# A decoder block's experts: scalings for copies, grouped optional pairs, a separate last block, and weight loads on another queue

**Profile.** How to read it: one execution, slowest core, us unless ns; L and a number is a source line. 1 busy time by engine, 2 the same in 40 slices (tenths; PEclk the granted TensorE clock), 3 DMA queues, 4 the chain that set the end, 5 groups by cost and what they waited for, 6 DMA issues and landing times.

```text
span 697.6 us, 13958 instructions
## 1 busy us (share of the span) xinstructions
PE 585.8 (84%) x3500; PEld 454.1 (65%) x3501; DVE 499.6 (72%) x1330; ACT 245.6 (35%) x471; POOL 283.9 (41%) x205
## 2 busy tenths in 40 slices
PE   6999899797797685378699798999989989899940
PEld 2444469585375564357587687887878878788740
DVE  2466688765758869767967949868687688887724
ACT  3555530013767542123124232232422423322204
POOL 7000020011545466566515618448382284741122
PEclk9999999999999986568899999999999999999985
DMA  8999409004000062222382864838668458444327
GB/s 272 330 335 336 130 1 242 0 1 181 2 1 31 1 229 104 74 95 72 82 243 61 204 151 120 218 69 206 156 157 204 90 129 214 82 92 91 69 24 240
DMA packets 75896, 93.19 MB, mean 134 GB/s; under 512 B 15824, under 2 KB 70992, under 8 KB 73040
## 3 DMA queue, kind: packets, MB, share of 16 engines
q1 hardware_dynamic: 63808, 78.81, 39.3%
q0 software_dynamic: 6864, 9.11, 7.4%
q10 hardware_dynamic: 5184, 4.79, 3.1%
HBM read 42.67 MB, written 31.67 MB: 107 GB/s over the span
## 4 chain that ended last, share of the span: by engine, by line
PE 51%; DVE 23%; issue 8%; ACT 6%; DMA 5%; ACTq 3%; POOL 2%; another core or an unknown queue 1%; SPq 0%; DVEq 0%; POOLq 0%
PE bank L2300 18%; PE bank L2312 10%; PE bank L1870 7%; DVE kept L1778 5%; PE bank L2029 4%; DVE region L1325 2%; DVE region L1323 2%; DMA region<-slots 1%; DVE small L1342 1%; DMA total<-region,rid 1%; PE bank L1879 1%; PE bank L1886 1%; DMA xcol<-xcol 1%; PE bank L2197 1%; ACT region L1198 1%
## 5 line engine op out<-in xcount | busy, mean ns | idle before, releaser
L2300 PE MATMUL bank<-experts_w,experts_x 128*128 (+1 forms) x864 | 219.4, 404 | 20.3 <-DVE xcol L1783 13.5
L2300 PEld LDWEIGHTS bank<-experts_w,experts_x 128*128 128x128 f32 x864 | 159.8, 191 | 56.8 <-issue 23.3
L899 POOL DMA_INDIRECT total<-region,rid x36 | 55.7, 1547 | 157.8 <-DVE region L1807 142.9
L2312 PEld LDWEIGHTS bank<-experts_w 128*128 128x128 f32 x840 | 105.7, 192 | 10.4 <-issue 7.9
L2312 PE MATMUL bank<-experts_w 128*128 x840 | 107.9, 285 | 5.2 <-DVE region L1807 4.8
L1150 ACT ACTIVATE region<-bank 128x512 f32<-128x512 f32 x72 | 42.5, 600 | 118.0 <-PE bank L2300 115.0
L1156 ACT CAST experts_w<-bank 128x512 fp32r<-128x512 f32 x70 | 40.0, 589 | 110.1 <-DVE bank L1792 106.2
L1783 DVE TENSOR_TENSOR xcol<-region,bank 128x512 f32<-128x512 f32 x72 | 49.1, 682 | 31.5 <-ACT region L1150 31.4
L770 POOL TENSOR_TENSOR small<-small 128x4 f32<-128x4 f32 (+5 forms) x19 | 25.0, 1319 | 103.5 <-DVE small L1334 84.3
L1870 PE MATMUL bank<-xcol,region 128*128 128x512 f32 x128 | 57.6, 607 | 7.5 <-DMA xcol<-in_xT 5.9
L879 POOL TENSOR_TENSOR experts_w<-wstage,experts_w 128x2048 f32 x12 | 55.0, 4603 | 12.6 <-ACT experts_w L1165 12.6
(11 more groups left out here) (359 smaller groups left out, 902.5 us busy)
## 6 DMA issues: line engine op xcount, KB each, us to landing
wstage<-in_w_exp SPq DMA_DIRECT2D x18, 1024.0 KB
xcol<-xcol SPq DMA_DIRECT2D x140, 128.0 KB
slots<-padrow SPq DMA_DIRECT2D x8, 2210.0 KB, 19.8
wstage<-in_w_exp SPq DMA_DIRECT2D x2, 3072.0 KB, 11.7
region<-slots ACTq DMA_DIRECT2D x36, 130.0 KB
xcol<-in_xT SPq DMA_DIRECT2D x4, 512.0 KB, 6.7
xtok<-in_x SPq DMA_DIRECT2D x1, 2048.0 KB, 13.1
region<-in_ctxT SPq DMA_DIRECT2D x1, 2048.0 KB, 8.2
```

The costliest lines, as they stand in the source:

```text
L899: pool.indirect_dma_start(out=total, out_offset=bass.IndirectOffsetOnAxis(ap=rid[:, s:s + 1], axis=0), in_=yout[:, s], in_offset=None, com ...
L2300: mm = pe.matmul(bank[2 * u + m][:, :], (xTh, xTl)[a][:, s, k, :], moving(off, w, m * KD * F + k * F + u * HALF, HALF), start=(k == 0 and ...
L2312: mm = pe.matmul(bank[6][:, 0:D], (high, low)[a][:, u, c, :], moving(off, w, 2 * KD * F + (4 * u + c) * D, D), start=(u == 0 and c == 0 an ...
```

**Old kernel.**

| what | value |
|---|---|
| time, median of 3 runs (lowest to highest) | 701.4 us (699.05 to 702.24) |
| the profiled execution: time, span | 699.11 us, 697.6 us |
| busy: PE, DVE, ACT, POOL | 585.8, 499.6, 245.6, 283.9 us |
| up products, line 2300: 864 matmuls | 219.4 us busy |
| down products, line 2312: 840 matmuls | 107.9 us busy |
| chain that ended last, by engine | PE 51%, DVE 23%, issue 8%, ACT 6%, DMA 5% |
| slice loads of the weights, SyncE's queue | 18 of 1024 KB |

**Reference program.**

```python
logits = x @ gate_w
mult, sel = _sparse_mixer_routing(logits)          # two experts per token, two weights
w = jnp.sum(mult[:, :, None] * (sel[:, :, None] == jnp.arange(E)[None, None, :]), axis=1)
h = jax.nn.silu(jnp.einsum('th,ehf->etf', x, w1)) * jnp.einsum('th,ehf->etf', x, w3)
out = jnp.einsum('etf,efh,te->th', h, w2, w)
x = _layernorm(x + out)
```

**Patch.** Four things change. `keep_meta` writes its two columns by two scalings by 1.0 in place of one copy. The optional pairs are tested in groups of two, so that a group that isn't needed is skipped at once. The last block's middle is copied to `hend` by ScalarE from `hmid` (VectorE multiplied it a second time before), with semaphores of its own, and its down product goes to bank 1 in place of bank 6. The loads of the weights' slices ahead (`load_ahead` with its helpers) move from SyncE's queue, where they followed each block's regrouping, to ScalarE's, between the high parts and the split of the weights; the first expert's three slices stay on SyncE.

```diff
         def all_pairs(eng, pair):
             more = eng.value_load(tab_n[0:1, 3:4], min_val=0, max_val=NB // 2 - SURE)
-            with eng.Fori(0, NB // 2 - SURE) as it:
-                with eng.If(more - it > 0):
-                    pair(it + 2)
+            with eng.Fori(0, (NB // 2 - SURE) // 2) as group:
+                with eng.If(more - group * 2 > 0):
+                    with eng.Fori(0, 2) as it:
+                        with eng.If(more - group * 2 - it > 0):
+                            pair(group * 2 + it + 2)
             with eng.Fori(0, SURE - 2) as it:
                 pair(it + (more + 2))
...
             def pair(p):              # SyncE
                 regroup(2 * p - 1, 1)
-                load_ahead(2 * p - 1)
                 regroup(2 * p, 0)
-                load_ahead(2 * p)
...
                     for u in range(2):        # ScalarE
                         high_turned(g - 1, u)
+                    if not isinstance(g, int) or g >= 2:
+                        load_ahead(g)
                     high_up(g)
...
             for u in range(2):
-                act.wait_ge(turned, 2 * last + (u + 1))
+                act.wait_ge(mid_done, 2 * last + (u + 1))
+                act.copy(hend[:, u].rearrange("p (c a r) -> p c a r", a=NC, r=CH),
+                         hmid[:, 1, :, 4 * u:4 * u + 4].rearrange("p a c r -> p c a r")).then_inc(hend_done, 1)
+            for u in range(2):
+                act.wait_ge(end_turned, u + 1)
                 act.copy(endTh[:, u], bank[2 * u][:, :].rearrange("p (c t) -> p c t", t=P)).then_inc(hTh_done, 1)
...
-                dve.tensor_copy(kept[:, s], meta[:, s, 3:5]).then_inc(meta_kept, 1)
+                dve.tensor_scalar(kept[:, s, 0:1], meta[:, s, 3:4], 1.0, None, ALU.mult)
+                dve.tensor_scalar(kept[:, s, 1:2], meta[:, s, 4:5], 1.0, None, ALU.mult).then_inc(meta_kept, 1)
...
-            for u in range(2):
-                dve.tensor_tensor(hend[:, u], gsil[:, u], bank[2 * u + 1][:, :], ALU.mult).then_inc(mid_done, 1)
             keep_meta(last, 1)
             for u in range(2):
                 low_turned(last, u, bank[2 * u], endTh, endTl)
             weigh(last - 1, 0)
-            weigh(last, 1)
+            weigh(last, 1, 1)
...
-                down(last, u, off, endTh, endTl)
+                down(last, u, off, endTh, endTl, 1)
```

More of the change, by code:

```diff
@@ L452, in decoder_kernel @@
         xg_loaded = [sem(f"xg{s}_loaded") for s in range(2)]
-        meta_kept = sem("meta_kept")
+        meta_kept, hend_done, end_turned = sem("meta_kept"), sem("hend_done"), sem("end_turned")
         grouped = [sem(f"h{s}_grouped") for s in range(2)]
@@ L583, in load_down @@
                 sp.dma_start(wstage[:, ACT_PART:], w_exp[bass.ds(e, 1)].squeeze(0)[:, ACT_PART:]).then_inc(w_down_loaded, 16)
[L585 to L603, removed]
             sp.wait_ge(y_sent[1], 16)
@@ L615, in _ @@
                 load_down(expert_of(2))
-            load_ahead(2)
             def pair(p):
                 regroup(2 * p - 1, 1)
-                load_ahead(2 * p - 1)
                 regroup(2 * p, 0)
-                load_ahead(2 * p)
             all_pairs(sp, pair)
@@ L1156, in high_turned, with expert_of, load_up, load_down @@
                 act.copy(hTh[:, u], bank[4 + u][:, :].rearrange("p (c t) -> p c t", t=P)).then_inc(hTh_done, 1)
+            def expert_of(n):
+                return act.value_load(tab_ev[0:1, bass.ds(n, 1)], min_val=0, max_val=E - 1)
+            def load_up(e, half):
+                part = slice(half * UP_PART, (half + 1) * UP_PART)
+                act.dma_start(wstage[:, part], w_exp[bass.ds(e, 1)].squeeze(0)[:, part]).then_inc(w_up_loaded, 16)
+            def load_down(e):
+                act.dma_start(wstage[:, ACT_PART:], w_exp[bass.ds(e, 1)].squeeze(0)[:, ACT_PART:]).then_inc(w_down_loaded, 16)
+            def event_of(g):
+                return act.value_load(tab_event[0:1, bass.ds(g, 1)], min_val=1, max_val=E - 1)
+            def load_ahead(g):
+                begun = act.value_load(tab_load[0:1, bass.ds(g, 1)], min_val=0, max_val=7)
+                far = not isinstance(g, int) or g > 3
+                with act.If(begun > 0):
+                    for n in range(2 if far else 1):
+                        with act.If((begun & (1 << n)) > 0):
+                            event = event_of(g - (n + 1))
+                            e = expert_of(event + 2)
+                            act.wait_ge(w_low_up, 2 * event + n)
+                            load_up(e, n)
+                    if far:
+                        with act.If((begun & 4) > 0):
+                            event = event_of(g - 3)
+                            e = expert_of(event + 2)
+                            act.wait_ge(w_ready, event + 2)
+                            load_down(e)
             def high_up(g):
@@ L1798, in low_turned, with weigh @@
                                   ALU.subtract).then_inc(hTl_done, 1)
-            def weigh(g, s):
+            def weigh(g, s, down_in=6):
                 dve.wait_ge(meta_kept, g + 1)
@@ L1806, in weigh @@
                 dve.wait_ge(down_done, 2 * g + 2)
-                dve.tensor_scalar(yout[:, s], bank[6][:, 0:D], kept[:, s, 1:2], None, ALU.mult).then_inc(yout_done, 1)
+                dve.tensor_scalar(yout[:, s], bank[down_in][:, 0:D], kept[:, s, 1:2], None, ALU.mult).then_inc(yout_done, 1)
             def pair(p):
@@ L2303, in up, with down @@
                 mm.then_inc(up_done, 1)
-            def down(g, u, off, high, low):
+            def down(g, u, off, high, low, into=6):
                 pe.wait_ge(hTh_done, 2 * g + (u + 1))
                 pe.wait_ge(hTl_done, 2 * g + (u + 1))
-                if u == 0 and (not isinstance(g, int) or g):
+                if into == 6 and u == 0 and (not isinstance(g, int) or g):
                     pe.wait_ge(yout_done, g)
@@ L2311, in down @@
                     for a, w in THREE:
-                        mm = pe.matmul(bank[6][:, 0:D], (high, low)[a][:, u, c, :],
+                        mm = pe.matmul(bank[into][:, 0:D], (high, low)[a][:, u, c, :],
                                        moving(off, w, 2 * KD * F + (4 * u + c) * D, D),
@@ L2315, in down, with last_turn @@
                 mm.then_inc(down_done, 1)
-            def last_turn(g, u):
-                pe.wait_ge(mid_done, 2 * g + (u + 3))
+            def last_turn(u):
+                pe.wait_ge(hend_done, u + 1)
                 for c in range(4):
                     mm = pe.transpose(bank[2 * u][:, c * P:(c + 1) * P], hend[:, u, c * P:(c + 1) * P], ident[:, :])
-                mm.then_inc(turned, 1)
+                mm.then_inc(end_turned, 1)
             def event_of(g):
@@ L2356, in _ @@
             for u in range(2):
-                last_turn(last, u)
+                last_turn(u)
             down(last - 1, 1, off, hTh, hTl)
```

**After the run.** Faster: a run takes 2.9% less time than it did.

The change made the kernel faster: 680.29 us (median of 4 runs, 678.56 to 683.27) against 700.74 us (4 runs, 699.05 to 702.24), a ratio of 0.9713 with a 95% interval of 0.9671 to 0.9755. The profiled span fell from 697.6 to 678.5 us.

A forecast was written before the change was run, and what follows sets the result against it. From about 340 to 664 us TensorE's up and down products were taken to set the pace, so its gaps count. 13.5 + 1.9 + 1.9 + 0.8 + 2 - 1 = 19.1 us off 701.4 gives about 682 us, range 675 to 692.

The forecast's parts named there:

- The held copy: The two-column copy to kept, 1450 ns on average, waits for GpSimd; two scalings need about 0.3 us, ending 13.5 us of TensorE waits.
- small gaps: TensorE's other 3 us of issue gaps, of which 2 us were counted as won because they follow held copies.
- The longest gap: TensorE's longest gap in the loop; the 12 matmuls behind it took 4.96 us instead of about 3.05, so 1.9 us less.
- Why the copy waits: A one-column scaling among GpSimd's weight splits takes 154 ns and is never held, so copies wait and scalings don't.
- The skipped pairs: Six optional pairs skipped before 401.38 us cost TensorE 3.71 us; three skipped groups should take half, 1.9 us less.
- slow start: TensorE's slow start behind the skipped pairs; perhaps 0.8 us less.
- The end: No gain at the end: the last scatter waited for the one before it, whose inputs are produced no earlier.
- The moved loads: ScalarE's row loads fall behind 1 MB slices, 1 us lost; strongest counter-case 23 us lost, 705 us (slower: 0.04).

**Why the prediction held its time, and which of its steps missed.**

The prediction said 682 us and the kernel took 680.29 us. The main cause is the one it named first: a two-column VectorE operation that waited behind GpSimd. Before, the copy that keeps a block's row numbers and weights took 1450 ns on average; as two operations of one column it takes some 147 ns each. The two scalings alone, put into the kernel before, brought it from 698.95 to 679.12 us, as much as the whole change.

- **The held copy.** Forecast: 13.5 us of TensorE's waits for VectorE's product, 1.9 us of slow matmuls behind the longest of them and 2 us of small gaps, 17.4 us in all. Measured with the scalings alone: 19.8 us. The size was nearly right, with two errors in it of opposite sign. The longest gap (6.16 us, and 1.9 us of slow matmuls) wasn't all won: VectorE then stood 6.3 us at a regrouping DMA, and TensorE lost 2.33 us and 1.5 us of slow matmuls (24 in 4.63 us, where 24 behind a gap otherwise took 3.13). On the other side the sum left out the small gaps of the down products behind held copies, six of 0.38 to 0.51 us. What is left of the 2.4 us between forecast and measurement is open.
- **Why the copy waits.** The prediction took the kind of operation as the reason: copies wait, scalings don't. That step was wrong. One scaling of two columns in place of the two scalings took 1533 ns on average and 719.42 us of time; two copies of one column took 147 ns and 681.5 us. Two columns from SBUF to SBUF are held, one isn't. That GpSimd holds them is read from the traces, as no run took its splits of the weights away: before, the 13 copies that met one of these GpSimd instructions took 2.36 to 8.80 us and ended within 0.04 us of the end of one, and the 23 others took 0.16 to 0.41 us. After, 19 of the 36 first scalings met one, and none took over 0.15 us.

  The Trainium skill has this in "SBUF — State Buffer", section "Who interferes with whom": copies and scalings on VectorE can take a mode that uses the port pair shared with GpSimd, and whichever of the two engines issues second waits. The Trainium skill's "VectorE: DVE Perf Modes", section "Mode 2×_2P", adds that the mode wants SBUF on both sides and an outermost dimension, other than one of size one, that is even, or odd and equal in source and destination. The traces agree for widths one and two: width two held, at 1533 ns (scaling) and 1515 ns (copy) on average, width one not, at 147 ns.
- **The skipped pairs.** Forecast: 1.9 us for half the skipping, and 0.8 us of the slow start behind it. In the trace of after the gap fell from 3.71 to 2.49 us and the 12 matmuls behind it still took 4.46 us (4.61 before): 1.4 us in all. With the loads back on SyncE's queue the gap was 1.88 us, and 1.99 us with the copy of two columns back as well, so half the skipping is shown there. The slow start was gone in the first of these (3.07 us) and there in the second (4.61 us), so the 0.8 us aren't shown. Why the gap stayed at 2.49 us with the loads on ScalarE's queue is open.
- **The end.** Forecast: nothing. From the last but one down product to the end it was 33.97 us before and 34.06 us after, since the last scatter still waits for the scatter before it.
- **The moved loads.** Forecast: a loss of 1 us, by row loads stuck behind slices. This term was the one mis-sized most. With the loads back on SyncE's queue and all else as in after, the kernel took 674.24 us, 6 us less than 680.29. The two ratios to before are 0.9713 (0.9671 to 0.9755) and 0.9649 (0.9625 to 0.9673), a difference of 4.5 us; their intervals just touch, so that the moved loads cost something is likely, and how much is uncertain. The way was also another one: TensorE hardly waited for rows (0.2 us), but ScalarE's SiLU waited for issue for 33.2 us in after against 1.8 us with the loads on SyncE. Every register, branch and DMA issue of the loads stands ahead of a SiLU there, and behind the SiLU stand VectorE's product and TensorE.

  How much this costs depends on the copy. With the copy of two columns back as well, the kernel took 697.2 us with the loads on SyncE and 720.42 us with them on ScalarE: 23 us. Of these the traces give 12.9 us to the up products' waits for VectorE's product (13.1 and 26.0 us), where the late product and the held copy add up, and some 6 us to slower up products (211.1 and 217.1 us busy in the loop).

So the time was met by luck in part, because misses cancelled. The copy gave 2.4 us more than forecast. The skipped pairs and the last block together gave some 4 us in place of 2.7: that is the step from the two scalings alone (0.9706 of before) to the same with these two edits (0.9649). The loads' move took back 4.5 to 6 us in place of 1.

About where the loads' cost lay the traces say this much; the loop took 314.75 us in after and 306.90 us with the loads back on SyncE's queue. 1.7 us are two gaps of 0.86 and 0.87 us ahead of up products, which waited for VectorE's product and don't show with the loads back. Another 1.7 us are two gaps that shrank: that behind the late regrouping, from 1.81 to 0.75 us, and that of the skipped pairs, from 2.49 to 1.88 us. Some 3 us are slow matmuls behind these two, which the trace with the loads back didn't have. These 3 us need not be the loads' doing: that trace is of an execution of 669.95 us, where the median is 674.24, and with two copies of one column and the loads still on ScalarE's queue, 24 matmuls behind a gap of 1.53 us also took only 3.13 us. The rest is open. That the regrouping DMA is late because two slices of 1 MB went into the same queue just ahead of it (in after SyncE issues them at 342.71 us and the regrouping at 344.00 us) is argued from the order of issue, and wasn't tried.

**What to carry to other kernels.**

An operation on a few numbers can be the costliest line of its engine in a loop (52.2 us of VectorE's here): look at the longest of its executions beside the median (before, the copy had 169 ns as median and 8796 ns as longest), and at what GpSimd does meanwhile. Where a small VectorE operation on two SBUF columns is seen to wait beside GpSimd, as here, write one column at a time. Before work is moved to an engine with idle time, ask whether that engine's instructions stand at the head of a chain: ScalarE was busy for 36% of the span, and still the registers, branches and DMA issues of 15 loads cost 4.5 to 6 us, and 23 us where the chain already had a delay.

**What the runs showed of the hardware.**

A held operation isn't always let in when the GpSimd instruction ahead of it ends. Timeline of before, 322 to 342 us:

```profile
325.43 15.44 POOL L851 TENSOR_TENSOR experts_w<-wstage,experts_w 128x512 fp32r<-128x512 f32 x12
...
332.10 8.80 DVE L1778 COPY kept<-meta 128x2 f32<-128x2 f32 x1
```

Each of these 12 operations took at most 1.9 us, yet the copy took 8.80 us, through eight of them, until the last was done at 340.87 us. At 596.00 us, where two longer ones of 4.6 us each stand behind one another, it was let in after the first. By the records the twelve overlap: 12 of 1.77 to 1.90 us fit into 15.44 us, so each starts before the one ahead of it has ended, while the two longer ones hardly overlap (9.17 us for both). Whether that is the reason wasn't tried. The Trainium skill ("SBUF — State Buffer", section "Who interferes with whom") has the second engine blocked until the first one's instruction finishes; the 8.80 us go beyond any single one of these, and there the measurement decides.

TensorE's clock fell behind some gaps and not behind others of the same length. Granted clock by windows of after (window: us; busy of PE, PEld, DVE, ACT, POOL; clock; DMA share; GB/s):

```profile
358.70:363.20 4.50, 4.50 (x25) 4.50 (x26) 3.72 (x13) 1.20 (x2) 1.54 (x1) 0.62 0.37 66
363.40:391.90 28.50, 26.21 (x150) 22.45 (x148) 18.63 (x52) 10.63 (x14) 21.63 (x7) 1.00 0.61 153
392.20:396.60 4.40, 4.40 (x13) 3.41 (x14) 1.65 (x4) 0.30 (x1) 0.76 (x2) 0.64 0.79 155
```

Behind the gaps of 1.81 and 2.49 us the mean clock was 0.62 and 0.64 of full speed for some 4.5 us, between them 1.00. Of the two levels, 1.2 and 2.4 GHz, the lower one held for most of these stretches. With the loads back on SyncE's queue a gap of 1.88 us was followed by a clock of 1.00, and by 12 matmuls in 3.07 us. In one kernel, that with the copy put back and the loads on ScalarE's queue, gaps of 1.93 us were followed by 12 matmuls in 3.06 us once and in 4.41 us another time. So such a gap costs its own length or some 1.5 us more.
